# Two-layer graph network: layer 1 without the difference on VectorE, and GpSimd's root ahead of its gathers

### What does this kernel compute?

```python
deg  = segment_sum(1, cf);  dinv = deg ** -0.5
w    = dinv[rf] * dinv[cf]
agg  = lambda h: segment_sum(w[:, None] * h[rf], cf)
H_hp = relu(h_hp - agg(h_hp))        # h_hp = x @ W_hp.T + b_hp
H_lp = relu(agg(x @ W_lp.T + b_lp))
H_i  = relu(x @ W_i.T + b_i)
a_k  = sigmoid(H_k @ wlin_k + blin_k)
x    = layernorm(x + a_h*H_hp + a_l*H_lp + a_i*H_i)
```

### What was edited?

The high part is no longer the product of a difference: TensorE adds x W_hp and y (-W_hp) in PSUM, with a negated copy of the weight (`wh_neg`) made once. VectorE's `l1_high` and its semaphore go. TensorE's identity products for the pair go as well; VectorE adds the two gated parts into `total` (`l1_pair`), in the place in its program where the total stood, and the total, now a sum from SBUF in place, goes to where the difference stood. The wait for `out_rdy` moves from the total to the pair. On GpSimd the root of g-1 is placed ahead of the gathers of g+3, takes over their wait for the indices, and the small addition that carried this wait goes.

```diff
             def l1_step(g, s4):                       # GpSimd
-                if not (isinstance(g, int) and g + 3 >= NG):
-                    gathers(g + 3, 1 - s4 % 2, h1_d, D, gat1, gidx1)
-                if not (isinstance(g, int) and g == 0):
-                    l1_rstds(g - 1, 1 - s4 % 2)
+                more = not (isinstance(g, int) and g + 3 >= NG)
+                if not (isinstance(g, int) and g == 0):
+                    l1_rstds(g - 1, 1 - s4 % 2, more)
+                if more:
+                    if isinstance(g, int):
+                        pool.wait_ge(gidx1, g + 4)
+                    for t in range(TG):
+                        nc.gpsimd.indirect_dma_start(out=gx[:, 1 - s4 % 2, t, 0:D], ...)
...
-            def l1_high(g):                           # VectorE
-                dve.wait_ge(hT_sb, g + 1)
-                dve.wait_ge(yT_sb, g + 1)
...
-                v.tensor_tensor(uT[:], xT[0], bank(0)..., ALU.subtract).then_inc(u_rdy, 1)
...
+            def l1_pair(g, s):
+                if not (isinstance(g, int) and g < 2):
+                    dve.wait_ge(out_rdy, g - 1)
+                dve.wait_ge(ay_rdy, g + 1)
+                v.tensor_tensor(total[s][:], ay[:, 0], ay[:, 1], ALU.add).then_inc(pair_rdy, 1)
...
             def l1_total(g, s):
                 dve.wait_ge(pair_rdy, g + 1)
                 dve.wait_ge(own_rdy, g + 1)
-                if not (isinstance(g, int) and g < 2):
-                    dve.wait_ge(out_rdy, g - 1)
-                v.tensor_tensor(total[s][:], bank(2 + 3 * s)..., own_sum[:, s], ALU.add).then_inc(res_rdy, 1)
+                v.tensor_tensor(total[s][:], total[s][:], own_sum[:, s], ALU.add).then_inc(res_rdy, 1)
...
                 l1_gate_scale(g)                      # VectorE's l1_step
                 if before_it:
+                    l1_pair(g - 1, 1 - s)
+                l1_gate_bias(g)
+                if before_it:
                     l1_total(g - 1, 1 - s)
-                l1_gate_bias(g)
-                if more:
-                    l1_high(g + 1)
...
-            def l1_early(g, s):                       # TensorE
+            def l1_products(g, s):
                 pe.wait_ge(hT_sb, g + 1)
-                l1_product(g, s, 2, xT[0], xi_ps)
+                l1_product(g, s, 0, xT[0], wk[:, 0, :], None)
+                l1_product(g, s, 2, xT[0], wk[:, 2, :], xi_ps)
                 pe.wait_ge(yT_sb, g + 1)
-                l1_product(g, s, 1, s1T[:], xl_ps)
-
-            def l1_pairs(g, s):
-                pe.wait_ge(ay_rdy, g + 1)
-                for k in range(2):
-                    last = mm(bank(2 + 3 * s), ident[:], ay[:, k]..., start=(k == 0), stop=(k == 1))
-                last.then_inc(pair_rdy, 1)
-
-            def l1_high(g, s):
-                pe.wait_ge(u_rdy, g + 1)
-                if not (isinstance(g, int) and g < 2):
-                    pe.wait_ge(res_rdy, g - 1)
-                l1_product(g, s, 0, uT[:], xh_ps)
+                l1_product(g, s, 1, s1T[:], wk[:, 1, :], xl_ps)
+                l1_product(g, s, 0, s1T[:], wh_neg[:], xh_ps, start=False)
...
+            a.activation(wh_neg[:], bank(5)[:, 0:D], ACT.Copy, scale=-1.0)   # ScalarE, once
```

More of the change, by code:

```diff
@@ L97, in build @@
         wk_in = sb("wk_in", [P, 3, D])
+        wh_neg = sb("wh_neg", [P, D])
         own2 = sb("own2", [P, P])
@@ L220, in build @@
         accg = sb("accg", [P, TG, D])
-        uT = sort_area[:, 1024:1536].rearrange("p (t n) -> p t n", t=TG)
         ay = sort_area[:, 4096:5632].rearrange("p (k t n) -> p k t n", t=TG, k=3)
@@ L350, in build @@
         yT_sb = sem("l1_yT_copied")
-        u_rdy = sem("l1_uT_ready")
         xi_ps = sem("l1_own_products_ready")
@@ L734, in _, with l1_rstds @@
                     pool.wait_ge(g_sct, 16 * k + (16 * NC + 16))
-            def l1_rstds(g, s):
+            def l1_rstds(g, s, indices=False):
                 if not (isinstance(g, int) and g < 2):
                     pool.wait_ge(out_rdy, g - 1)
+                if indices:
+                    pool.wait_ge(gidx1, g + 5)
                 pool.wait_ge(var1, g + 1)
@@ L744, in l1_step @@
             def l1_step(g, s4):
-                if not (isinstance(g, int) and g + 3 >= NG):
-                    gathers(g + 3, 1 - s4 % 2, h1_d, D, gat1, gidx1)
+                more = not (isinstance(g, int) and g + 3 >= NG)
                 if not (isinstance(g, int) and g == 0):
-                    l1_rstds(g - 1, 1 - s4 % 2)
+                    l1_rstds(g - 1, 1 - s4 % 2, more)
[3 more added lines that the diff above has]
+                    for t in range(TG):
+                        nc.gpsimd.indirect_dma_start(out=gx[:, 1 - s4 % 2, t, 0:D], out_offset=None, in_=h1_d,
+                                                     in_offset=bass.IndirectOffsetOnAxis(ap=gidx[:, 1 - s4 % 2, t:t + 1], axis=0),
+                                                     bounds_check=last_node, oob_is_err=False).then_inc(gat1[1 - s4 % 2], 16)
             for g in range(4):
@@ L1254, in l1_dots @@
                 last.then_inc(dots_rdy, 1)
-            def l1_high(g):
-                dve.wait_ge(hT_sb, g + 1)
-                dve.wait_ge(yT_sb, g + 1)
-                if not (isinstance(g, int) and g == 0):
-                    dve.wait_ge(xh_ps, g)
-                v.tensor_tensor(uT[:], xT[0], bank(0).rearrange("p (t n) -> p t n", t=TG), ALU.subtract).then_inc(u_rdy, 1)
             def l1_gate_scale(g):
@@ L1281, in l1_total @@
                 dve.wait_ge(own_rdy, g + 1)
-                if not (isinstance(g, int) and g < 2):
-                    dve.wait_ge(out_rdy, g - 1)
-                v.tensor_tensor(total[s][:], bank(2 + 3 * s).rearrange("p (t n) -> p t n", t=TG), own_sum[:, s], ALU.add).then_inc(res_rdy, 1)
+                v.tensor_tensor(total[s][:], total[s][:], own_sum[:, s], ALU.add).then_inc(res_rdy, 1)
             def l1_stats(g, s):
@@ L1314, in l1_step @@
                 s = s4 % 2
-                more = not (whole and g + 1 >= NG)
                 before_it = not (whole and g == 0)
@@ L1341, in _ @@
             l1_indices(2, 0)
-            l1_high(0)
             for g in range(4):
@@ L1350, in _ @@
             l1_shift(NG - 2, 0)
+            l1_pair(NG - 1, 1)
             l1_total(NG - 1, 1)
@@ L1665, in l1_sums @@
                     pe.wait_ge(yT_sb, g)
-                    pe.wait_ge(u_rdy, g)
                 for t in range(TG):
@@ L1677, in l1_sums, with l1_product @@
                 last.then_inc(yT_ps, 1)
-            def l1_product(g, s, k, src, done):
+            def l1_product(g, s, k, src, weight, done, start=True):
                 if not (isinstance(g, int) and g < 2):
@@ L1682, in l1_product @@
                 for t in range(TG):
-                    last = mm(bank(2 + 3 * s + k)[:, t * P:(t + 1) * P], src[:, t, :], wk[:, k, :], start=(t == 0), stop=True,
+                    last = mm(bank(2 + 3 * s + k)[:, t * P:(t + 1) * P], src[:, t, :], weight, start=(start and t == 0), stop=True,
                               skip_group_check=True)
-                last.then_inc(done, 1)
-            def l1_early(g, s):
+                if done is not None:
+                    last.then_inc(done, 1)
+            def l1_products(g, s):
                 pe.wait_ge(hT_sb, g + 1)
-                l1_product(g, s, 2, xT[0], xi_ps)
+                l1_product(g, s, 0, xT[0], wk[:, 0, :], None)
+                l1_product(g, s, 2, xT[0], wk[:, 2, :], xi_ps)
                 pe.wait_ge(yT_sb, g + 1)
-                l1_product(g, s, 1, s1T[:], xl_ps)
-            def l1_pairs(g, s):
-                pe.wait_ge(ay_rdy, g + 1)
-                for k in range(2):
-                    last = mm(bank(2 + 3 * s), ident[:], ay[:, k].rearrange("p t n -> p (t n)"), start=(k == 0), stop=(k == 1))
-                last.then_inc(pair_rdy, 1)
-            def l1_high(g, s):
-                pe.wait_ge(u_rdy, g + 1)
-                if not (isinstance(g, int) and g < 2):
-                    pe.wait_ge(res_rdy, g - 1)
-                l1_product(g, s, 0, uT[:], xh_ps)
+                l1_product(g, s, 1, s1T[:], wk[:, 1, :], xl_ps)
+                l1_product(g, s, 0, s1T[:], wh_neg[:], xh_ps, start=False)
             def l1_step(g, s4, quarter, half, more=2):
@@ L1707, in l1_step @@
                 if more > 0:
-                    l1_early(g + 1, 1 - s)
-                    l1_high(g + 1, 1 - s)
+                    l1_products(g + 1, 1 - s)
                 if more > 1:
@@ L1712, in l1_step @@
                     l1_sums(g + 2, s, half)
-                l1_pairs(g, s)
             pe.wait_ge(own2_rdy, 1)
@@ L1717, in _ @@
             l1_sums(0, 0, None)
-            l1_early(0, 0)
+            l1_products(0, 0)
             l1_transposes(1, 1, None)
-            l1_high(0, 0)
             l1_sums(1, 1, None)
@@ L1728, in _ @@
                 l1_step(g, g % 4, None, None, 2 if g + 2 < NG else 1)
-            l1_pairs(NG - 1, 1)
         @block.scalar
```

(3 more changed lines are left out.)

### What did one profiled run look like?

One profiled execution on the slowest core, in us unless ns is written; L12 is line 12 of the kernel. 1 busy time (PEld: TensorE's weight loads), 2 busy tenths in 40 slices (PEclk: granted clock), 3 DMA queues, 4 the chain that ended last, 5 costly groups with the idle time before them and its releaser, 6 DMA issues.

```text
span 1790.2 us, 48783 instructions
## 1 busy us (share of the span) xinstructions
PE 1645.6 (92%) x11364; PEld 1340.4 (75%) x11364; DVE 1527.5 (85%) x7634; ACT 1210.9 (68%) x3559; POOL 1350.7 (75%) x1545
## 2 busy tenths in 40 slices
PE   2669999589999999999999968999999999999996
PEld 1445555378888888888888857888878878888874
DVE  9879999768777777777777767999999999999997
ACT  1426666346666666666666655888888888888887
POOL 8108999977777777777777737888888888888883
PEclk8559999889999999999999989999999999999998
DMA  1000000047777777787777744544444544544542
GB/s 44 1 1 0 0 0 0 25 117 180 187 185 189 187 183 189 185 185 189 187 188 183 188 126 109 134 125 131 135 125 130 135 125 130 136 125 130 135 125 70
DMA packets 366376, 220.27 MB, mean 123 GB/s; under 512 B 31902, under 2 KB 345801, under 8 KB 366342
## 3 DMA queue, kind: packets, MB, share of 16 engines
q1 hardware_dynamic: 340323, 193.73, 42.6%
q0 software_dynamic: 25088, 25.85, 5.9%
q10 hardware_dynamic: 931, 0.30, 0.1%
HBM read 168.26 MB, written 77.10 MB: 137 GB/s over the span
## 4 chain that ended last, share of the span: by engine, by line
PE 53%; DVE 15%; POOL 12%; issue 9%; ACT 8%; DVEq 1%; ACTq 1%; DMA 0%; POOLq 0%; SPq 0%
PE psum L1598 9%; ACT sort_area L1922 7%; POOL src_oh L644 6%; PE psum L1683 5%; PE psum L1612 5%; PE psum L1578 5%; PE psum L1571 4%; PE psum L1584 4%; PE psum L1587 4%; PE psum L1676 4%; PE psum L1669 4%; POOL dinv L650 3%; DVE nat_area L1251 3%; DVE sort_area L1262 3%; PE psum L1562 2%
## 5 line engine op out<-in xcount | busy, mean ns | idle before, releaser
L699 POOL DMA_INDIRECT gx<-h_scratch,gidx x392 | 435.6, 1111 | 118.5 <-issue 104.3
L699 POOL DMA_INDIRECT gx<-in_x,gidx x392 | 420.9, 1074 | 115.3 <-issue 90.0
L1911 ACT ACTIVATE sort_area<-psum,gates 128x128 f32<-128x128 f32 x1176 | 313.8, 398 | 3.2
L1251 DVE SCALAR_TENSOR_TENSOR nat_area<-psum,vec 128x128 f16<-128x128 f32 x1176 | 255.3, 284 | 0.1
L1696 PE MATMUL psum<-sort_area,ident 128*128 128x512 f32 x392 | 186.5, 599 | 6.4 <-ACT sort_area L1911 6.4
L1598 PE MATMUL psum<-wz,xT 128*128 128x256 f32 x784 | 185.2, 378 | 0.0
L644 POOL TENSOR_SCALAR src_oh<-iota,sort_s 128x128 f16<-128x128 f32 x200 | 121.4, 614 | 84.3 <-ACT sort_s L1799 84.3
L1598 PEld LDWEIGHTS psum<-wz,xT 128*128 128x128 f32 x784 | 148.3, 189 | 30.2
L1825 ACT ACTIVATE s1T<-psum 128x512 f32<-128x512 f32 x196 | 117.1, 598 | 71.7 <-PE psum L1587 52.5
L1669 PE MATMUL psum<-oh,gx 128*128 128x128 f32 x784 | 152.8, 277 | 3.9 <-DMA gx<-h_scratch,gidx 3.9
L1676 PE MATMUL psum<-own,h1g 128*128 128x128 f32 x784 | 152.6, 277 | 0.0
(11 more groups left out here) (371 smaller groups left out, 4496.0 us busy)
## 6 DMA issues: line engine op xcount, KB each, us to landing
h_scratch<-h2g SPq DMA_DIRECT2D x97, 258.0 KB
xg<-in_x SPq DMA_DIRECT2D x97, 256.0 KB, 3.8
xT<-in_xT SPq DMA_DIRECT2D x97, 256.0 KB
h_scratch<-h1g SPq DMA_DIRECT2D x97, 256.0 KB
h1g<-h_scratch SPq DMA_DIRECT2D x97, 256.0 KB
out<-sort_area SPq DMA_DIRECT2D x97, 256.0 KB, 2.2
h2g<-h_scratch SPq DMA_DIRECT2D x49, 258.0 KB
locb<-rows_scratch SPq DMA_DIRECT2D x98, 128.0 KB
```

The lines of the kernel that those rows point to most:

```text
L699: nc.gpsimd.indirect_dma_start(out=gx[:, s, t, 0:width], out_offset=None, in_=table, in_offset=bass.IndirectOffsetOnAxis(ap=gidx[:, s, t:t ...
L1251: last = v.scalar_tensor_tensor(dot_junk[:, k, t, :], bank(2 + 3 * s + k)[:, t * P:(t + 1) * P], 0.0, vec[:, k * D:(k + 1) * D], ALU.max, ...
L1911: last = a.activation(ay[:, k, t, :], bank(2 + 3 * s + k)[:, t * P:(t + 1) * P], ACT.Relu, scale=gates[:, k, t:t + 1])
```

### How fast was the old version?

| | |
|---|---|
| median of 3 runs | 1794.87 us (1794.23 to 1796.43) |
| profiled execution, its own time | 1792.01 us |
| its span | 1790.2 us |
| span of the stage 1300 to 1500 us | 200.00 us |
| PE busy in it | 194.46 us |
| PE weight load busy in it | 162.17 us |
| VectorE busy in it | 190.71 us |
| ScalarE busy in it | 169.76 us |
| GpSimd busy in it | 161.51 us |
| granted TensorE clock in it | 1.00 |
| VectorE difference L1262, mean of one | 680 ns |
| TensorE pair product L1696, four matmuls of one group | 1.72 us |
| TensorE product L1683, eight matmuls of one operand | 0.89 us |

### Faster or slower?

New time over old: 1.1127, so slower.

The changed kernel took 1998.4 us (median of 5 runs, 1995.36 to 2002.49) against 1796.43 us for the kernel before, measured again beside it in 5 runs: 1.1127 times as long, 95% interval 1.1109 to 1.1146, about 202 us more.

A forecast was written before the change was run, and what follows sets the result against it. A ring over two groups was taken to bound the kernel: its pieces sum to 16.9 us, 8.44 a group against 7.10. The extra 1.34 us times about 95 groups gives 127 us, hence 1922 us, range 1875 to 1965.

The forecast's parts named there:

- a ring over two groups: Layer 1 steady stage: GpSimd's root, now ahead of the gathers, closes a dependency loop through ScalarE's apply and VectorE's variance.
- the length of the ring: Layer 1 steady stage: the loop takes 16.9 us for two groups, 8.44 us each, against 7.10 before.
- pair to end of variance: VectorE, layer 1: from the total's place, where the pair now stands, to the end of the variance, 3.53 us.
- hand-overs: Between engines in the loop: two of them, about 0.45 us together.
- root: GpSimd, layer 1: the root of group g-1, ahead of the gathers, takes 1.04 us.
- gathers: GpSimd, layer 1: the four gathers of group g+3 take 5.42 us.
- landing: From the end of the fourth gather to TensorE's first sum, 2.19 us.
- sums, copy and apply to the next pair: TensorE, then ScalarE: from the first sum to VectorE's next total, where the pair now stands, 4.25 us.
- a risk upwards: TensorE: a lower granted clock from its new idle time could stretch the sums; no size was given.
- this half: The changed arithmetic on VectorE and TensorE: worth nearly nothing, since VectorE stays near 7.0 us a group.

### Why was the prediction wrong in size and right in mechanism?

**The main cause, and it was named.** The forecast said that GpSimd's root ahead of the gathers closes a ring over two groups: variance of group g-1, root, gathers of g+3, sums of g+3, copy, apply of g-1, pair of g+1, variance of g+1. It does. With GpSimd's new order alone, on the old arithmetic, the kernel took 1992.8 us (one run); with the new arithmetic alone 1785.5 us; with both 1998.4 us, against 1796.4 us before. The order is the cause: on the new arithmetic it costs 213 us. Before, the gathers of g+3 started with VectorE's copy of their indices (the first at 1406.53), and the variance of g-1 came 3.2 us later (1409.78). Their sums began at 1416.36, 9.8 us after the first gather, room for the 5.4 us of issue and some 2 us of landing. Behind the root this lead is gone. For those gathers the root is unrelated work, but it waits for the variance of g-1, which follows the pair of g-1 on VectorE. That pair waits for the apply of g-3, which stands on ScalarE behind the copy of the sums of g+1. The apply was tested as a link: with it ahead of the two copies, and nothing else changed, the changed kernel took 1839.3 us (one run).

**The step that failed: the length of the ring.** The forecast was 16.9 us for two groups, 8.44 each, and 1922 us. Measured were 18.51 us in one turn read in full, 18.33 in the mean of the turns between 1300 and 1700 us, 9.17 a group, and 1998 us for the kernel, above the range that ended at 1965. Piece by piece, forecast and measured in the one turn: pair to end of variance 3.53 and 3.57; hand-overs 0.45 and 0.29; root 1.04 and 1.42; gathers 5.42 and 5.37; landing (from the end of the last gather's issue to the first sum) 2.19 and 1.88; sums, copy and apply to the next pair 4.25 and 5.98. The sum of the differences is 1.6 us, and the last piece has 1.7 of it. Inside that piece the copy and the apply took 2.16 us, 0.1 less than before; the sums took 3.82 us instead of 1.99. So the term that was mis-sized is TensorE's sums behind the wait, taken at full clock. Over 22 turns they took 3.28 us in the mean (2.13 to 3.82), 1.3 more than forecast, and the root 0.4 more; the landing was 2.32 in the mean, near the forecast.

**Why the sums grew.** In the turn read in full TensorE stood still for 3.4 us ahead of them, waiting for the gathers, and the granted clock of the sums was 0.50, that is 1.2 GHz instead of 2.4. The Trainium skill, page "TensorE: Matmul & The Clock Gate", section "Part 1: The HAM clock gate", describes just these two levels and says that "the default state is throttled, and activity releases the throttle"; this trace agrees, with 1.00 in the busy stretch ahead of the idle one and 0.50 behind it. The forecast mentioned the clock as a risk upwards and left it out of the sum. It should have been in it, since in the forecast's own ring the sums start only when the gathers land. The kernel before even had the price: at the start of layer 1 its first sums, from 1079.38 on, stand behind a wait of 3.92 us for the gathers too, and took 3.74 us until their copy, at a granted clock of 0.53.

```profile
1083.12 0.60 ACT L1825 ACTIVATE s1T<-psum 128x512 f32<-128x512 f32 x1 [7.03 <-PE psum L1676]
```

With this in place of 1.99 us the sum comes to 18.6 us a turn and about 2005 us (an estimate from these rows). With two useless products of 512 columns put into the wait of every second group of the changed kernel, the sums took 2.25 us in the mean and the kernel 1932.5 us (one run), 66 us less, although TensorE did more work. That is close to the 1922 us of the forecast.

**Also mis-sized: the root.** It took 1.42 us, not 1.04, and its place decides: with the order alone it took 1.39 us in the mean, with the arithmetic alone 1.05. In its new place it starts beside VectorE's sum of the own rows (1484.67), which reads two operands from SBUF; in its old place it ran beside the dot products, which take one operand from PSUM. The Trainium skill, "GPSIMD Engine Reference", section "Specifications", says that GpSimd shares its SBUF interfaces with VectorE and that instructions of VectorE with two SBUF inputs contend. The trace agrees as far as it goes, 0.38 us; no run took the sum of the own rows away from beside the root.

**The arithmetic: worth a little more than nothing.** The forecast gave this half next to nothing, since VectorE's load stays. Alone it made the kernel 0.55% faster (1785.5 us against 1795.4, ratio 0.9945, interval 0.9929 to 0.9962): a group takes 7.00 us in the mean instead of 7.08. The likely reason is a second ring, over one group, that the trace of the kernel before shows: the difference, TensorE's product of it, transposes and sums, the copy, the apply, and then the total (1413.51), behind which the next difference stands.

```profile
1407.10 0.68 DVE L1262 TENSOR_TENSOR sort_area<-xT,psum 128x512 f32<-128x512 f32 x1
...
1407.83 1.16 PE L1683 MATMUL psum<-wk,sort_area 128*128 128x128 f32 x8 [0.21 <-DVE sort_area L1262]
...
1411.25 0.60 ACT L1825 ACTIVATE s1T<-psum 128x512 f32<-128x512 f32 x1
...
1411.74 1.64 ACT L1922 ACTIVATE sort_area<-s2T,shift_o,rstd_o 128x128 f32<-128x128 f32 x4
```

The new arithmetic opens it, and VectorE is then busy for 96.7% of the stretch from 1300 to 1500 us, instead of 95.4%. This is read from the traces; no run took it apart. So the change held a gain of some 10 us, and the order hid it under 200.

**The range.** It ran only 43 us above the centre. A risk that was seen, and that costs 1.8 us a turn where the sums run at half clock (0.9 a group, some 85 us over 95 groups), asks for a range that holds it, or for a place in the sum.

### What carries over to other kernels?

Before an instruction is put ahead of another on the same engine, ask what it waits for and follow that wait around: if it leads back to something that the second instruction feeds, through all the in-order engines between, add up the ring and divide by the groups it spans. If that is above the present time per group, it sets the new time, however idle every engine then looks; and the longest wait in the profile is then no bottleneck but the slack of an engine in the ring.
Where the ring holds work of TensorE right behind a long wait (here 3.4 us), put the half clock into the sum, by rows at that level, and let the range reach down to the full clock: here three of 22 such stretches kept it.

### What did the runs show of the hardware that was not expected?

- Useless matmuls made the kernel faster: two products of 512 columns in the wait of every second group took it from 1998 to 1933 us, since nearly all sums behind them ran at 1.00 and not at 0.50. In the kernel with the new arithmetic alone, TensorE idle for 18 us of 200 in short pieces kept 1.00.
- The granted clock does not follow the length of the last wait alone: in the changed kernel three of 22 sums kept 1.00 behind waits of 3.06 to 3.83 us, and in the kernel with the apply ahead of the copies four of 26 ran slow, at up to 3.67 us, behind waits of 1.8 to 2.0 us.
- The same products in every group gave back almost nothing (1984 us): the landing of the last gather went from 2.32 to 3.47 us in the mean where three transfers of 256 KB were issued within 1 us of it. Over the five kernels with the new order the mean landing falls as the store, the first of these transfers, is issued earlier: 3.47 us with the store 1.0 us ahead of the last gather, 2.75 with 2.1, 2.32 and 2.14 with 2.6, and 1.76 with 3.6. The DMA engines also stay busy longer behind the last gather: its issue ended at 1493.21, and their share was

```profile
1493.00:1494.00 1.00, 0.73 (x2) 0.49 (x3) 0.96 (x9) 1.00 (x6) 0.22 (x1) 1.00 0.85 102
1494.00:1495.00 1.00, 1.00 (x3) 0.19 (x1) 0.86 (x6) 1.00 (x6) 0.34 (x1) 1.00 0.92 265
```

  and 0.68 in the microsecond after that. In the changed kernel the issue ended at 1491.83, and the share was 0.66 from 1492 to 1493 and 0.00 from there to the first sum at 1493.71. No run took the transfers away, so the cause stays what the five traces suggest.
- The turns come unevenly: in the changed kernel the ring of every second group is tight and the other one has slack, so the pairs follow each other after 7.05 and 11.46 us. Near 1520 us of the trace the two rings change roles. A mean per group hides this; the waits, with 12 long ones in 200 us and not 22, show it.
